# Initialising an SBUF accumulator from an on-chip bias by VectorE copy in place of broadcast DMAs

## The edit

The bias is loaded once, both halves, to columns 1024 to 2047 of `extra` on all partitions (512 KB), when the sorting of edges is over. VectorE fills `agg` from it by one broadcast copy of 128 x 10 x 512 for each half: before half 0 after the store of `inv_dram`, which reads from `agg`, and before half 1 after the store of `agg`. GpSimd no longer waits for the store of `agg` nor issues a fill. SyncE, which reuses the same columns of `extra` later, waits for both fills.

```diff
+        bias_t = [extra[:, i * H:(i + 1) * H] for i in (2, 3)]
...
                             if (n, s, m) == (5, 0, 4):
                                 sp.wait_ge(u_summed, 16)
+                                sp.wait_ge(agg_set, NH)
...
+            def set_agg(half):
+
+                dve.tensor_copy(agg[0:TP, :, :], bias_t[half][0:TP, :].unsqueeze(1).to_broadcast([TP, NT, H])).then_inc(agg_set, 1)
+                dve.wait_ge(agg_set, half + 1)
+
             dve.wait_ge(idx_ready, 2)
+            dve.wait_ge(bias_in, 16)
+            dve.wait_ge(s_inv, 16)
+            set_agg(0)
...
-                                        dve.wait_ge(agg_set, 16)
...
+                dve.wait_ge(agg_out, 16)
+                set_agg(1)
                 split(0, 0, 1)
                 split(1, 1, 1)
-                dve.wait_ge(agg_set, 32)
...
-            def set_agg(half):
-                pool.dma_start(agg[0:TP, :, :], bias[half * H:(half + 1) * H].unsqueeze(0).unsqueeze(0).to_broadcast([TP, NT, H])
-                               ).then_inc(agg_set, 16)
...
                 if n == 3:
+                    pool.wait_ge(oh_ready, EC // NB)
+                    pool.dma_start(extra[:, 2 * H:4 * H], bias.unsqueeze(0).to_broadcast([P, D])).then_inc(bias_in, 16)
                     pool.wait_ge(idx_ready, 1)
                     pool.dma_start(inv_dram.rearrange("(p c) o -> p (c o)", p=P), big[:, 2048:2048 + NT * R]).then_inc(s_inv, 16)
                     pool.wait_ge(s_inv, 16)
                     pool.wait_ge(idx_ready, 2)
-                    set_agg(0)
                 if n == 4:
                     pool.wait_ge(agg_added, PAIRS + MB)
                     pool.dma_start(agg_dram.rearrange("(t p) c -> p t c", p=TP), agg[0:TP, :, :]).then_inc(agg_out, 16)
-                    pool.wait_ge(agg_out, 16)
-                    set_agg(1)
```

More of the change, by code:

```diff
@@ L153, in build @@
         s_inv = sem("s_inv")
+        bias_in = sem("bias_in")
         scratch_free = sem("scratch_free")
```

## The program it belongs to

```python
N, D, R, E = (1250, 1024, 8, 10000)       # shapes of x; 20000 edges come in
def _rgcn(x, edge_index, edge_type, weight, root, bias):
    src, dst = (edge_index[0], edge_index[1])
    msgs = x[src]
    out = x @ root + bias
    n = x.shape[0]
    for r in range(weight.shape[0]):
        mask = (edge_type == r).astype(x.dtype)
        sums = jax.ops.segment_sum(msgs * mask[:, None], dst, num_segments=n)
        cnt = jax.ops.segment_sum(mask, dst, num_segments=n)
        mean = sums / jnp.maximum(cnt, 1.0)[:, None]
        out = out + mean @ weight[r]
    return out
u = _rgcn(x, edge_index, edge_type, weight, root, bias)
z = jnp.concatenate([u, x], axis=1) @ w_gate + b_gate
h = jnp.tanh(u) * z + x * (1.0 - z)
```

## Where the time went without the edit

| what | value |
|---|---|
| time, median of 3 runs | 1610.79 us (1609.26 to 1611.55) |
| span of the profiled execution | 1608.1 us |
| TensorE matmul busy | 1516.9 us, 94% |
| VectorE / GpSimd / ScalarE busy | 1047.0 / 842.0 / 541.8 us |
| the chain that ended last, by engine | TensorE 76%, VectorE 7%, DMA 5%, GpSimd 5%, ScalarE 3%, issue 2% |
| fill of `agg` by DMA (GpSimd's queue, L1203) | 2 x 2560 KB |
| store of `agg` (L1250), issued at 1032.9 us | 9.1 us to landing; GpSimd waits 8.4 us for it |
| chain of waits at the start of half 1's chunks | store of `y_dram` 13.70 us from 1043.72; `rz_dram` store 4.04 us from 1058.12; gather 3.46 us from 1062.31; TensorE's first edge matmul at 1067.36 |
| VectorE's add into `agg`, 128x512 | 687 ns |

### One profiled run, no edit

One profiled execution on the slowest core, in us unless ns is written; L12 is line 12 of the kernel. 1 busy time (PEld: TensorE's weight loads), 2 busy tenths in 40 slices (PEclk: granted clock), 3 DMA queues, 4 the chain that ended last, 5 costly groups with the idle time before them and its releaser, 6 DMA issues.

```text
span 1608.1 us, 22334 instructions
## 1 busy us (share of the span) xinstructions
PE 1516.9 (94%) x6780; PEld 1177.8 (73%) x6780; DVE 1047.0 (65%) x1757; ACT 541.8 (34%) x841; POOL 842.0 (52%) x740
## 2 busy tenths in 40 slices
PE   6999999999999899999999999989979999997859
PEld 5877777777777678778788787867757777766634
DVE  6467806984981356565255565539868888489996
ACT  3311132111111334333233343325434545444522
POOL 3222213222321677777377777248766766188840
PEclk9999999999999899999999999989989999999979
DMA  6343432222224655556355555576685777655555
GB/s 213 111 156 116 147 127 90 66 78 77 72 70 103 173 170 176 171 163 185 116 165 168 164 175 162 183 208 208 210 206 155 234 205 204 208 192 194 177 205 220
DMA packets 110081, 258.27 MB, mean 161 GB/s; under 512 B 19005, under 2 KB 20660, under 8 KB 109978
## 3 DMA queue, kind: packets, MB, share of 16 engines
q0 software_dynamic: 39536, 111.78, 26.1%
q1 hardware_dynamic: 69290, 141.03, 25.2%
q10 hardware_dynamic: 1152, 4.19, 0.6%
HBM read 187.47 MB, written 72.03 MB: 161 GB/s over the span
## 4 chain that ended last, share of the span: by engine, by line
PE 76%; DVE 7%; DMA 5%; POOL 5%; ACT 3%; issue 2%; DVEq 1%; SPq 0%; POOLq 0%; ACTq 0%
PE yb L514 21%; PE yb L516 20%; PE yb L515 20%; PE ab L495 3%; DVE msg_lo L993 3%; PE ab L496 2%; DMA y_dram<-evict 2%; DMA gath<-y_dram,idx_all 2%; PE perm_b L505 2%; POOL agg L1289 1%; POOL agg L1287 1%; PE yb L626 1%; PE cnt_b L495 1%; PE perm_b L495 1%; POOL agg L1284 1%
## 5 line engine op out<-in xcount | busy, mean ns | idle before, releaser
L514 PE MATMUL yb<-w_hi,xt_hi 128*128 128x512 f32 (+1 forms) x1680 | 671.7, 400 | 12.5 <-DVE xt_lo L330 9.2
L516 PE MATMUL yb<-w_hi,xt_lo 128*128 128x512 f32 (+1 forms) x1680 | 665.1, 396 | 0.0
L515 PE MATMUL yb<-w_lo,xt_hi 128*128 128x512 f32 (+1 forms) x1680 | 664.1, 395 | 0.0
L514 PEld LDWEIGHTS yb<-w_hi,xt_hi 128*128 128x128 f32 (+1 forms) x1680 | 314.4, 187 | 92.7 <-DVE xt_lo L330 11.7
L516 PEld LDWEIGHTS yb<-w_hi,xt_lo 128*128 128x128 f32 (+1 forms) x1680 | 313.9, 187 | 78.1
L515 PEld LDWEIGHTS yb<-w_lo,xt_hi 128*128 128x128 f32 (+1 forms) x1680 | 314.4, 187 | 75.2
L658 ACT ACTIVATE evict<-yb 128x512 f32<-128x512 f32 (+1 forms) x190 | 113.0, 595 | 691.4 <-PE yb L516 673.8
L1198 POOL DMA_INDIRECT gath<-y_dram,idx_all x264 | 269.9, 1023 | 124.3 <-issue 58.5
L1162 POOL TENSOR_TENSOR w_lo<-w_stage,w_hi 128x512 fp32r<-128x512 f32 x96 | 147.4, 1536 | 335.7 <-ACT w_hi L642 320.1
L1195 POOL DMA_INDIRECT w_slot<-inv_dram,idx_all x176 | 175.9, 999 | 101.8 <-DVE idx_all L996 40.6
L993 DVE SCALAR_TENSOR_TENSOR msg_lo<-gath,w_slot,msg_hi 128x512 fp32r<-128x512 f32 x132 | 99.1, 751 | 143.1 <-ACT msg_hi L710 142.8
(11 more groups left out here) (232 smaller groups left out, 1628.4 us busy)
## 6 DMA issues: line engine op xcount, KB each, us to landing
w_stage<-in_weights SPq DMA_DIRECT2D x174, 256.0 KB, 3.3
y_dram<-evict SPq DMA_DIRECT2D x144, 256.0 KB
agg<-in_ffn_weight POOLq DMA_DIRECT2D x16, 512.0 KB, 4.5
rz_dram<-evict SPq DMA_DIRECT2D x27, 256.0 KB
agg<-in_bias POOLq DMA_DIRECT2D x2, 2560.0 KB, 21.2
agg<-in_x SPq DMA_DIRECT2D x9, 512.0 KB, 4.2
agg<-rz_dram SPq DMA_DIRECT2D x9, 512.0 KB, 3.5
gath<-y_dram,idx_all POOLq DMA_INDIRECT x264, 3.8
```

The source lines that it names most:

```text
L514: pe.matmul(o, xh, w_hi[:, s, k, :], start=k == 0, stop=False)
L515: pe.matmul(o, xh, w_lo[:, s, k, :], start=False, stop=False)
L516: return pe.matmul(o, xl, w_hi[:, s, k, :], start=False, stop=k == KT - 1)
```

## On the chip

New time over old: 0.9907, so faster.

| | before | after |
|---|---|---|
| median | 1610.03 us (1608.14 to 1611.55, 4 runs) | 1595.01 us (1594.25 to 1595.70, 4 runs) |
| profiled execution, its own time / span | 1611.57 / 1608.1 us | 1595.32 / 1592.1 us |
| granted clock, mean | 0.98 | 0.986 |

The ratio is 0.9907, with a 95% interval of 0.989 to 0.9924: 15.0 us less. (The table ahead of the prediction set the span of before against the median; its own execution took 1611.57 us.)

What follows compares the result with a forecast made beforehand. TensorE was taken to bound the kernel, standing still at each half's edge chunks. Gains of 7.1 + 7.6 + 2 x 2.5 = 19.7 us, less 1.5 us, gave 1592.5 us, between 1586 and 1601.

Steps and rivals of the forecast that it cites:

- The main cause: Start of each half's edge chunks: fills of 21.2 us slow the last y_dram stores; gathers and TensorE wait.
- The gathers start some 9 us earlier: Start of the edge chunks: without the fills the gathers start some 9 us earlier, before TensorE needs them.
- about 4 us for an undisturbed store: Last store of y_dram ahead of the gathers: without the fills it should land about 4 us after its issue.
- Both stalls vanish, 7.1 + 7.6 us: TensorE's standstills at the start of both halves' edge chunks should vanish, giving 7.1 and 7.6 us.
- The second term: TensorE's stall at the start of half 1's edge chunks, put at 7.6 us lost.
- The clock, 2 x 2.5 us: Matmuls behind each stall run at about half rate; regaining this was put at 2.5 us per stall.
- Stall and clock together: Both TensorE stalls plus the half-rate matmuls behind them: 7.1 + 7.6 + 2 x 2.5 = 19.7 us gained.
- VectorE's fills cost nothing: VectorE's two new fills of agg fall where it waits for gathers, so they were priced at zero.
- the bias load delays nothing that matters: The small bias load delays the store of inv_dram by a few microseconds, still ahead of the gathers.
- The bound: Each VectorE fill of 5120 elements takes at most 6.9 us, from 687 ns for 512 elements.
- What half 1 gives back: Half 1's chunks, paced partly by VectorE, may not keep all of the gain: 1.5 us taken off.
- The way to end slower: Earlier gathers slow stores and weight loads like the fills; stalls stay, fills add 13.8 us: about 1625 us; slower 0.02.

## Review

### Why the prediction was right

**The main cause.** The gain of 15.0 us (1610.03 to 1595.01 us) comes from taking the traffic of two 2560 KB broadcast fills away from the last stores of `y_dram`, for which the gathers and behind them TensorE waited. Each fill was in flight for 21.2 us, and the first gather was issued 13.6 us (half 0) and 13.1 us (half 1) after the last store of the half, one of 196 KB; now it is 3.1 us in both halves. With the fills' traffic put back, and VectorE still filling `agg`, the kernel took 1614.0 us, 3.3 us more than before. With only GpSimd's wait for the store of `agg` put back it took 1595.8 us, so giving up that wait is worth nothing measurable.

**The gathers start some 9 us earlier.** This held: 10.2 us in half 0 (517.75 in place of 527.98 us). The about 4 us for an undisturbed store came near by luck. It was read from the 3.79 us of a store issued at 524.09 us, which was taken for the last one of the half. That store belongs to the next unit, was issued while the fill was still in flight, and the gathers did not wait for it; the last one was issued at 514.39 us.

**Both stalls vanish, 7.1 + 7.6 us.** They did. TensorE's waits at the first edge matmul, 7.1 and 6.5 us, are gone: it is busy 20.00 of 20 us in 520:540 us, where it was 12.92. The second term was 1.1 us too large: of the 7.6 us that TensorE lacked in 1050:1100 us, only 6.5 us were that wait. The rest was short waits within the edge chunks, which stayed (2.1 us in 1040:1090 us of the changed kernel). The change of half 0 alone gave 10.3 us, of half 1 alone 5.6 us.

**The clock, 2 x 2.5 us.** The step held, with a somewhat larger cost. Behind the stall the granted clock was 0.51 for 5.89 us (535.25:541.14) and 0.50 for 5.84 us (1067.36:1073.20), the level of 1.2 GHz in place of 2.4. By these rows I estimate up to 5.89 x 0.49 = 2.9 us for each stall. In the changed kernel the clock is 1.00 in both places. Stall and clock together were forecast at 19.7 us; up to the first root add the trace shows 18.6 us, 9.3 for each half. The Trainium skill, "TensorE: Matmul & The Clock Gate", section "Part 1: The HAM clock gate (the "warmup" mystery)", says that the clock which reaches the array follows from how busy it has been of late; the trace agrees, with half-rate matmuls right behind idle stretches of 7.1 and 6.5 us.

**VectorE's fills cost nothing.** This held, and so did the step that the bias load delays nothing that matters: the store of `inv_dram` has landed at 509.5 us, where half 0's copy starts, and the first gather comes at 517.75. The bound was 6.9 us each, from an add of 512 elements in 687 ns; the copy took 2.83 us, 5120 / 2827 = 1.81 elements a nanosecond against 512 / 687 = 0.75. It runs while VectorE waits for gathers. The Trainium skill, "VectorE: DVE Perf Modes", section "Mode 2×_2P — use both read ports for one tensor", says that a copy from SBUF to SBUF can handle two fp32 elements a cycle and an operation on two tensors cannot; the trace agrees.

**What half 1 gives back: forecast 1.5 us, measured about 3 us.** This was the term of the sum that was mis-sized most. The root adds are VectorE's adds of the ten tiles of unit 17, one half of the root product, into `agg`. Of the 18.6 us at the first of them 15.9 us were left at the last one; the medians differ by 15.0 us, against the forecast 18.2. I had put it down to VectorE's pace in general. What happened is narrower. In unit 17 GpSimd's `w_lo` (it writes the low part of the next unit's weights) begins 0.23 to 0.66 us after a `msg_lo` (VectorE's low part of the scaled rows), which then takes 2.1 to 2.5 us in place of 0.75; six did after the change, four before, and two tiles grew from 6.1 to 7.7 us. With one wait that keeps `w_lo` behind `msg_lo` in that unit none was long, the stretch from first to last root add was 83.6 us in place of 88.0, and the kernel took 1587.9 us, ratio 0.9867. With that wait in both, a kernel with half 0 alone changed took 9.05 us more than one with both halves changed, where it was 5.4 us without it; that rests on medians, as the traces do not show where the difference arises. The Trainium skill, "SBUF — State Buffer", section "Who interferes with whom", says that a VectorE instruction with two SBUF inputs contends with a GpSimd instruction that reads SBUF; `msg_lo` reads `gath` and `msg_hi`, `w_lo` reads `w_stage` and `w_hi`, and the trace agrees. The same section says that the order of issue decides who is blocked; here `msg_lo` was recorded 0.63 us ahead of `w_lo`, and it was `msg_lo` that grew to 2.49 us while `w_lo` kept its 1.31 us, so in the recorded starts the measurement says otherwise.

**The way to end slower,** by which the earlier gathers would slow stores and loads as much as the fills had, did not come about: both stalls are gone, and in 508.2:527 us the DMA share is 0.37, where it was 0.82 in 508.2:536.5 us of before.

**What stays open.** Why half 1's change always brings the engines into the worse alignment in unit 17 is not settled. The kernels with it had six long `msg_lo` there in all three traces, the others four or five. Ahead of that unit they had seven against none or one, and there the stretch was scarcely longer (70.0 us from the store of unit 16's third tile to the first root add, 1061.76 to 1131.8, against 70.2 us, 1080.20 to 1150.4, in before), so it is not the number of long ones alone that sets the price. In before and after TensorE also stands still for 7.5 and 7.1 us in the middle of that unit, and the tiles differ from there on. The wait is for a gather of 16.8 and 16.5 us, where the median gather takes 3.8 us; GpSimd issued it right behind its 2500 KB transfer from `agg_dram` to `rz_dram`, which took 18 us. That looks like the same trouble as with the fills, left in place, but nothing was run to vary it. Nor was the size of the fill varied, so how its traffic and the stores share the DMA engines is shown only by the landing times.

### What to carry to other kernels

Ask of every large DMA that nothing urgent needs what else is in flight beside it: a fill of 21 us on another queue moved the gathers from 3 us behind the last store's issue to 13 us, and TensorE with them. A constant that is broadcast was cheap to write from SBUF by an engine that waited anyway (2.83 us). When a change moves a stage by some microseconds, compare the means of the same instructions before and after; one that grew without a change of its own points to a neighbour that now runs beside it.

### What the runs showed of the hardware

- Beside a broadcast fill of 2560 KB issued on another queue, a 256 KB store took 14.35 us, and the first gather came 13.6 and 13.1 us after the issue of the last 196 KB store; without the fill it came 3.1 us after it. With the fill put back that store took 13.64 us.
- A copy of 128 x 512 fp32 in SBUF, broadcast to 128 x 5120, took 2.83 us on VectorE.
- `msg_lo` (128 x 512, two SBUF inputs) took 0.75 us in unit 17 when GpSimd's `w_lo` (also two SBUF inputs) began 0.73 us or more behind its start, and 2.1 to 2.5 us when it began 0.23 to 0.66 us behind it. `w_lo` took 1.3 us in every case.
- VectorE's add of `agg` and a PSUM bank (0.69 us) was not longer with `w_lo` beside it.
